# A graph layer on one core: its first four tiles with the remainder of x multiplied last, gate rows on another queue

## The edit

Projections g of the first four tiles are made in two sweeps: x_hi·w_hi and x_hi·w_lo first, all four x_lo·w_hi last. The first projections e go to banks tr[2] and tr[3]. The gate rows are loaded from GpSimd's queue, and turned between x's first two tiles. ScalarE rounds W_gcnb ahead of x's first tile; the remainder of W_gcnb is made on VectorE and no longer on GpSimd, and VectorE makes the four x remainders in one row, ahead of all four reductions. The matmuls on zeros are half as wide and twice as many (the last one not).

```diff
--- before.py
+++ after.py
@@ -32,7 +32,7 @@
     FIRST = PRO
     HEAD = 4
     LAST = TILES - 1
-    WARM = (7, 1, 1)
+    WARM = (14, 2, 1)
     PAIRS = TILES // 2
 
 
@@ -107,10 +107,10 @@
 
 
         def bank_g(t):
-            return acc_e[t % 2] if 2 <= t < HEAD else acc_g[t % 2]
+            return acc_e[t] if t < 2 else acc_g[t % 2]
 
         def bank_e(t):
-            return acc_g[t % 2] if t < 2 else acc_e[t % 2]
+            return tr[2 + t] if t < 2 else acc_e[t % 2]
 
         w_sa_in = sem("w_sa_in")
         w_gcnb_in = sem("w_gcnb_in")
@@ -208,10 +208,6 @@
         def _(sp):
 
             nc.sync.dma_start(x_in[:, 0], x_pairs[0]).then_inc(x_loaded[0], 16)
-            nc.sync.dma_start(gate_rows[0:2 * KC, :],
-                              Wa.rearrange("o (c p) -> (o c) p", p=P)).then_inc(gate_rows_in, 16)
-            nc.sync.dma_start(gate_rows[2 * KC:4 * KC, :],
-                              Wb.rearrange("o (c p) -> (o c) p", p=P)).then_inc(gate_rows_in, 16)
             nc.sync.dma_start(a_spread, a_sa.partition_broadcast(P)).then_inc(a_in, 16)
             for n in range(1, PAIRS):
                 if n >= 2:
@@ -248,6 +244,10 @@
             pool.wait_ge(ident_zero, 1)
             nc.gpsimd.affine_select(out=ident[:], in_=ident[:], compare_op=ALU.not_equal, fill=1.0, base=0,
                                     pattern=[[-1, P]], channel_multiplier=1).then_inc(ident_ready, 1)
+            nc.gpsimd.dma_start(gate_rows[0:2 * KC, :],
+                                Wa.rearrange("o (c p) -> (o c) p", p=P)).then_inc(gate_rows_in, 16)
+            nc.gpsimd.dma_start(gate_rows[2 * KC:4 * KC, :],
+                                Wb.rearrange("o (c p) -> (o c) p", p=P)).then_inc(gate_rows_in, 16)
             nc.gpsimd.memset(norm_consts[:, 0:1], EPS_NORM).then_inc(norm_consts_ready, 1)
             nc.gpsimd.memset(norm_consts[:, 1:2], -0.5).then_inc(norm_consts_ready, 1)
             pool.wait_ge(norm_consts_ready, 2)
@@ -271,9 +271,6 @@
                 nc.gpsimd.tensor_scalar(row[:, t % ROWS], row[:, t % ROWS], moments[:, t % ROWS, 0:1], rstd[:, t % 2],
                                         ALU.subtract, ALU.mult).then_inc(out_ready, 1)
 
-            pool.wait_ge(w_gcnb_hi, 1)
-            nc.gpsimd.tensor_tensor(w_lo[:, :, C_G:C_G + D], w_raw[:, :, C_G:C_G + D],
-                                    w_hi[:, :, C_G:C_G + D].bitcast(F32), ALU.subtract).then_inc(w_gcnb_lo, 1)
             pool.wait_ge(w_sa_hi, 1)
             nc.gpsimd.tensor_tensor(w_lo[:, :, 0:D], w_raw[:, :, 0:D], w_hi[:, :, 0:D].bitcast(F32),
                                     ALU.subtract).then_inc(w_sa_lo, 1)
@@ -303,6 +300,8 @@
                     pe.wait_ge(x_loaded[t // 2], LOADED)
                 if t >= PRO:
                     pe.wait_ge(xT_lo_ready, t - PRO + 1)
+                if HEAD + 2 <= t < HEAD + 4:
+                    pe.wait_ge(h_lo_ready, t - HEAD - 1)
                 if t == SPREAD_AT + 5:
                     pe.wait_ge(sl_spread, 1)
                 for k in range(KC):
@@ -311,76 +310,78 @@
                 last.then_inc(xT_tr, 1)
 
             def project_g(t):
-                begin_g(t)
-                end_g(t)
-
-            def begin_g(t):
+                leading_g(t)
+                multiply_lo(bank_g(t), t, C_G, G_COLS)
+                rest_g(t)
+
+            def leading_g(t):
                 pe.wait_ge(xT_hi_ready, t + 1)
-                if HEAD <= t < HEAD + 2:
-                    pe.wait_ge(h_lo_ready, t - HEAD + 1)
                 if t >= HEAD:
                     pe.wait_ge(y_lo_ready, t - 1)
                 if t == 0:
                     pe.wait_ge(w_gcnb_hi, 1)
                     pe.wait_ge(small_hi, 1)
                 multiply_hi(bank_g(t), xT_hi, t, C_G, G_COLS, True)
+
+            def rest_g(t):
                 pe.wait_ge(xT_lo_ready, t + 1)
-                multiply_hi(bank_g(t), xT_lo, t, C_G, G_COLS, False)
-
-            def end_g(t):
-                if t == 0:
-                    pe.wait_ge(w_gcnb_lo, 1)
-                    pe.wait_ge(gate_w_lo, 1)
-                multiply_lo(bank_g(t), t, C_G, G_COLS).then_inc(proj_g_done, 1)
+                multiply_hi(bank_g(t), xT_lo, t, C_G, G_COLS, False).then_inc(proj_g_done, 1)
 
             def project_e(t):
-                if t < HEAD:
-                    pe.wait_ge(y_lo_ready, t + 1)
+                if t < 2:
+                    pe.wait_ge(xT_lo_ready, t + 3)
+                elif t < HEAD:
+                    pe.wait_ge(y_lo_ready, t - 1)
                 else:
                     pe.wait_ge(h_lo_ready, t - 1)
                 if t == 0:
                     pe.wait_ge(w_sa_hi, 1)
                     pe.wait_ge(small_hi, 2)
                 multiply_hi(bank_e(t), xT_hi, t, 0, E_COLS, True)
-                multiply_hi(bank_e(t), xT_lo, t, 0, E_COLS, False)
                 if t == 0:
                     pe.wait_ge(w_sa_lo, 1)
                     pe.wait_ge(score_w_lo, 1)
-                multiply_lo(bank_e(t), t, 0, E_COLS).then_inc(proj_e_done, 1)
+                multiply_lo(bank_e(t), t, 0, E_COLS)
+                multiply_hi(bank_e(t), xT_lo, t, 0, E_COLS, False).then_inc(proj_e_done, 1)
 
             def multiply_hi(ps, xt, t, col, cols, first):
                 for k in range(KC):
-                    nc.tensor.matmul(ps[:, 0:cols], xt[:, t % PRO, k * P:(k + 1) * P], w_hi[:, k, col:col + cols],
-                                     start=(first and k == 0), stop=False)
+                    last = nc.tensor.matmul(ps[:, 0:cols], xt[:, t % PRO, k * P:(k + 1) * P],
+                                            w_hi[:, k, col:col + cols], start=(first and k == 0),
+                                            stop=(not first and k == KC - 1))
+                return last
 
             def multiply_lo(ps, t, col, cols):
                 for k in range(KC):
-                    last = nc.tensor.matmul(ps[:, 0:cols], xT_hi[:, t % PRO, k * P:(k + 1) * P],
-                                            w_lo[:, k, col:col + cols], start=False, stop=(k == KC - 1))
-                return last
+                    nc.tensor.matmul(ps[:, 0:cols], xT_hi[:, t % PRO, k * P:(k + 1) * P], w_lo[:, k, col:col + cols],
+                                     start=False, stop=False)
 
             def keep_busy(count):
                 for _ in range(count):
-                    nc.tensor.matmul(acc_g[1][:], e_hi[:, 0, 0:P], e_hi[:, 0, 0:4 * P], start=True, stop=True)
+                    nc.tensor.matmul(acc_g[1][:, 0:2 * P], e_hi[:, 0, 0:P], e_hi[:, 0, 0:2 * P], start=True, stop=True)
 
             pe.wait_ge(warm_ready, 1)
             keep_busy(WARM[0])
             pe.wait_ge(ident_ready, 1)
             transpose_x(0)
             keep_busy(WARM[1])
-            transpose_x(1)
             pe.wait_ge(gate_rows_in, 2 * LOADED)
             nc.tensor.transpose(tr[3][:, 0:4 * KC], gate_rows[:], ident[0:4 * KC, 0:4 * KC]).then_inc(gate_cols_tr, 1)
+            transpose_x(1)
             keep_busy(WARM[2])
-            begin_g(0)
-            begin_g(1)
+            leading_g(0)
+            leading_g(1)
             transpose_x(2)
-            end_g(0)
             pe.wait_ge(gate_w_lo, 1)
             transpose_x(3)
-            end_g(1)
-            project_g(2)
-            project_g(3)
+            pe.wait_ge(w_gcnb_lo, 1)
+            for t in range(2):
+                multiply_lo(bank_g(t), t, C_G, G_COLS)
+            for t in range(2, HEAD):
+                leading_g(t)
+                multiply_lo(bank_g(t), t, C_G, G_COLS)
+            for t in range(HEAD):
+                rest_g(t)
             project_e(0)
             transpose_x(4)
             project_e(1)
@@ -525,18 +526,16 @@
             nc.scalar.dma_start(w_raw[:, :, C_G:C_G + D],
                                 W_gcnb.rearrange("(k p) d -> p k d", p=P)).then_inc(w_gcnb_in, 16)
             nc.scalar.dma_start(w_raw[:, :, 0:D], W_sa.rearrange("(k p) d -> p k d", p=P)).then_inc(w_sa_in, 16)
-            split_x(0)
             act.wait_ge(w_gcnb_in, LOADED)
             nc.scalar.copy(w_hi[:, :, C_G:C_G + D], w_raw[:, :, C_G:C_G + D]).then_inc(w_gcnb_hi, 1)
+            split_x(0)
             split_x(1)
             act.wait_ge(w_sa_in, LOADED)
             nc.scalar.copy(w_hi[:, :, 0:D], w_raw[:, :, 0:D]).then_inc(w_sa_hi, 1)
-            split_x(2)
-            take_y(0)
-            split_x(3)
-            take_y(1)
-            take_y(2)
-            take_y(3)
+            for t in range(2, HEAD):
+                split_x(t)
+            for t in range(HEAD):
+                take_y(t)
             scale_node(0)
             take_h(0)
             split_x(4)
@@ -665,8 +664,7 @@
                 split_x(t + 2)
                 take_h(t)
 
-            nc.vector.memset(e_hi[:, 0].bitcast(F32), 0.0).then_inc(warm_ready, 1)
-            split_x(0)
+            nc.vector.memset(e_hi[:, 0, 0:2 * P].bitcast(F32), 0.0).then_inc(warm_ready, 1)
```

(15 more changed lines are left out.)

## The computation

```python
type_sum = adj @ x                                      # the same adj for a and b
attn_a = sigmoid(concat([type_sum, x], 1) @ Wa.T + ba)  # attn_b with Wb, bb
h = x @ W_sa
s_left, s_right = h @ a_sa[0, :256], h @ a_sa[0, 256:]
scores = s_left[:, None] + s_right[None, :]
e = where(adj != 0, exp(-leaky_relu(scores, 0.01)), 0.0)
x_a = (e / (sum(e, 1, keepdims=True) + 1e-05)) @ h
x_b = adj @ (x @ W_gcnb) + b_gcnb
x = layernorm(x + sigmoid(attn_a * x_a + attn_b * x_b))
```

## Baseline

| | |
|---|---|
| Time, median of 3 runs | 195.11 us (194.78 to 195.2) |
| Profiled execution: its own time | 195.09 us |
| Its span | 193.3 us |
| TensorE (PE) busy | 185.3 us, 96% |
| VectorE (DVE) busy | 159.9 us, 83% |
| ScalarE (ACT) busy | 143.2 us, 74% |
| GpSimd (POOL) busy | 53.3 us, 28% |
| Chain that ended last, by engine | PE 94%, DVE 3% |
| From 8 to 12 us: PE, DVE, ACT, POOL busy of 4.00 | 3.21, 3.97, 1.95, 2.48 |
| From 12 to 16 us: the same | 4.00, 3.11, 3.13, 0.33 |
| Granted TensorE clock from 0 to 32 us | 1.00 |

### Its profile

One profiled execution on the slowest core, in us unless ns is written; L12 is line 12 of the kernel. 1 busy time (PEld: TensorE's weight loads), 2 busy tenths in 40 slices (PEclk: granted clock), 3 DMA queues, 4 the chain that ended last, 5 costly groups with the idle time before them and its releaser, 6 DMA issues.

```text
span 193.3 us, 4345 instructions
## 1 busy us (share of the span) xinstructions
PE 185.3 (96%) x1519; PEld 183.0 (95%) x1519; DVE 159.9 (83%) x454; ACT 143.2 (74%) x343; POOL 53.3 (28%) x75
## 2 busy tenths in 40 slices
PE   7899999999999999999999999999999999999980
PEld 5699999999999999999999999999999999999970
DVE  1787887889999999888888888887988888887653
ACT  2558999999979788787878787878787878642320
POOL 1620011020232606151515142424222232323131
PEclk9999999999999999999999999999999999999996
DMA  5699699969999998939694949484925000000100
GB/s 174 208 202 227 148 204 148 88 109 178 186 271 184 137 157 134 192 61 142 107 187 75 180 67 178 79 169 79 146 54 109 31 0 27 3 31 0 31 27 27
DMA packets 41398, 22.97 MB, mean 119 GB/s; under 512 B 34312, under 2 KB 39072, under 8 KB 41376
## 3 DMA queue, kind: packets, MB, share of 16 engines
q1 hardware_dynamic: 38352, 12.99, 34.6%
q0 software_dynamic: 2480, 9.18, 28.9%
q10 hardware_dynamic: 544, 0.52, 0.8%
HBM read 20.58 MB, written 2.11 MB: 117 GB/s over the span
## 4 chain that ended last, share of the span: by engine, by line
PE 94%; DVE 3%; issue 0%; POOLq 0%; ACT 0%; POOL 0%
PE acc_e L446 16%; PE acc_g L422 16%; PE acc_e L439 16%; PE acc_e L441 15%; PE acc_g L425 15%; PE acc_e L353 4%; PE acc_g L353 4%; PE acc_e L358 2%; PE acc_g L364 2%; PE tr L309 2%; PE acc_g L358 2%; DVE e_full L680 1%; PE tr L454 1%; PE acc_g L420 1%; DVE e_lo L641 0%
## 5 line engine op out<-in xcount | busy, mean ns | idle before, releaser
L422 PE MATMUL acc_g<-y,adjT 128*128 128x260 f32 x256 | 64.3, 283 | 0.0
L439 PE MATMUL acc_e<-h,e_hi 128*128 128x258 f32 x256 | 62.3, 281 | 0.0
L441 PE MATMUL acc_e<-h,e_hi 128*128 128x256 f32 x240 | 60.0, 282 | 0.0
L425 PE MATMUL acc_g<-y,adjT 128*128 128x256 f32 x240 | 59.5, 280 | 0.0
L573 ACT CAST e_hi<-e_full 128x512 fp32r<-128x512 f32 x64 | 39.7, 621 | 26.5 <-PE acc_e L446 24.9
L555 ACT ACTIVATE expo<-sl_row,score_n 128x256 f32<-128x256 f32 x112 | 50.5, 499 | 0.0
L735 DVE TENSOR_TENSOR e_lo<-e_full,e_hi 128x512 fp32r<-128x512 f32 x64 | 44.0, 687 | 7.0 <-ACT e_hi L573 6.8
L422 PEld LDWEIGHTS acc_g<-y,adjT 128*128 128x128 f32 x256 | 48.2, 188 | 0.0
L439 PEld LDWEIGHTS acc_e<-h,e_hi 128*128 128x128 f32 x256 | 47.7, 190 | 0.0
L425 PEld LDWEIGHTS acc_g<-y,adjT 128*128 128x128 f32 x240 | 45.4, 189 | 0.0
L441 PEld LDWEIGHTS acc_e<-h,e_hi 128*128 128x128 f32 x240 | 45.1, 188 | 0.0
(11 more groups left out here) (89 smaller groups left out, 226.4 us busy)
## 6 DMA issues: line engine op xcount, KB each, us to landing
adj_in<-in_adj_dram POOLq DMA_DIRECT2D x16, 512.0 KB, 6.0
x_in<-in_x_dram SPq DMA_DIRECT2D x8, 256.0 KB, 4.4
out_dram<-row SPq DMA_DIRECT2D x16, 128.0 KB, 1.7
sl_row<-sl_dram POOLq DMA_DIRECT2D x1, 768.0 KB, 7.0
w_raw<-in_L_gnn_W_gcnb_dram ACTq DMA_DIRECT2D x1, 256.0 KB, 4.0
w_raw<-in_L_gnn_W_sa_dram ACTq DMA_DIRECT2D x1, 256.0 KB, 4.2
expo<-in_L_gnn_a_sa_dram SPq DMA_DIRECT2D x1, 256.0 KB, 4.8
adj_turned<-adj_in SPq DMA_TRANSPOSE x16, 5.0
```

The costliest lines, as they stand in the source:

```text
L422: last = nc.tensor.matmul(ps_g[:, 0:D + 4], blk, y[:, j, HI_PASS_G], start=(j == 0), stop=(j == TILES - 1))
L425: last = nc.tensor.matmul(ps_g[:, FEAT], blk, y[:, j, LO_PASS], start=False, stop=False, skip_group_check=True)
L439: nc.tensor.matmul(ps_e[:, 0:D + 2], blk, h[:, j, HI_PASS_E], start=(j == 0), stop=False)
L441: nc.tensor.matmul(ps_e[:, FEAT], blk, h[:, j, LO_PASS], start=False, stop=False, skip_group_check=True)
```

## Forecast, written ahead of the run

Before the first projection e, VectorE was taken as the bound. Its chain of about 4.6 us from 5.7 put projection e near 10.6, not 11.39; counting 0.7 us gained gave 194.4 us, range 193.8 to 195.2.

## Timing with the edit

The edit cost 1.4% of the run time.

The changed kernel took 197.69 us (median of six runs, 197.36 to 198.73) against 195.09 us before, also the median of six: ratio 1.0141, 95% interval 1.0131 to 1.0151. It is slower by 2.6 us; 194.4 us had been forecast.

A forecast was written before the change was run, and what follows sets the result against it.

The forecast's parts named there:

- on a queue without x ahead I expect about 5.3: Start of the kernel: gate rows, turned at 5.93 us before, expected about 5.3 on GpSimd's queue, so VectorE starts at 5.7.
- The strongest way to the other side: Gate rows land late on GpSimd's queue, near 7.5 us; projection e about 0.9 us late, 196.0 us; slower: chance 0.13.
- the prediction's own steps: From gate rows to projection e: rows about 5.3, VectorE starts 5.7, score columns rounded near 10.4, projection e near 10.6 us.
- 0.7 us were counted: Whole run: first projection e 0.8 us earlier, VectorE's later y and h work somewhat less, so 0.7 us gained.
- 10.6 had been forecast: First projection e: starts near 10.6 us and not 11.39, 0.8 us less, after score columns rounded near 10.4.
- not at 5.7: VectorE's start on the gate columns: claimed at 5.7 us, with the gate rows expected at about 5.3.
- 4.6 had been summed: VectorE from the gate columns: small operations 0.35, W_gcnb 0.69, four remainders 1.65, four reductions 1.9; about 4.6 us.
- not 1.9: VectorE's four reductions ahead of the score columns: claimed to take 1.9 us with their reads.
- reached the end nearly whole, as forecast: From the first projection e on, TensorE runs without a wait, so gains before it should reach the end.

## Looking back

### Why the prediction was wrong

**The main cause.** Moving two loads of 2 KB each from SyncE's queue to GpSimd's made them land at about 8.0 us, where they had been there by 5.6 to 5.9 at the latest. With that one move undone the changed kernel took 194.31 us instead of 197.69; with that one move alone the kernel before took 197.31 us instead of 195.09. All else in the change, taken together, gains 0.8 us.

**The step that failed: "on a queue without x ahead I expect about 5.3".** The argument was that the loads had stood behind x's first pair in SyncE's queue, and that an empty queue would be quicker. They came at about 8.0 us. The step read the queue and not what the queues share. Nor did the row that it rested on show a landing: before it turned the gate rows at 5.93 us TensorE waited for nothing that the profile shows, so they may have been there earlier. In the changed kernel the loads of a_sa and of x's second pair are issued on SyncE at 1.24 and 1.74 us, and W_sa on ScalarE at 1.24, 256 KB each and all ahead of the second gate load at 2.48 us. From 3 to 7 us the DMA engines moved 374, 243, 348 and 353 GB/s in one microsecond after the other, and of the gate rows' 64 packets only one had moved by 6.0 us. With these loads held back until the gate rows were in, the second gate load landed 2.3 us after its issue instead of 5.5. On SyncE's queue they had stood ahead of a_sa and of x's second pair; the move gave that place away. Whether the lost place or GpSimd's queue beside large loads decided is not shown, since no run had the gate rows on SyncE's queue behind those loads. A late issue was not it: put first in GpSimd's program, the loads were issued at 1.26 and 2.03 us, close to the 1.24 and 1.69 us on SyncE's queue, and still were not used before 7.78 us. Nor did VectorE hold them up, which in the changed kernel did nothing from 1.12 to 8.26 us.

The Trainium skill, in "DMA: Bandwidth & Descriptors", section "Specifications", puts the first byte at about 1 us on GpSimd's path and 0.6 us on the other. The nearest the runs come is 1.8 us or more from issue to the first packets with the other loads held, and 4.2 us beside them, so the difference of 0.4 us between the paths is not what decided here. The same page, in "Queues, rings and completion order", says that each DMA engine takes turns, packet by packet, between the queues that have work for it; by that a small load should soon get its turn. The trace doesn't show it: with fewer loads beside them these packets moved from 3.5 us on, and with all of them only one had by 6.0 us. Whether their descriptors were late or their turn was, no row tells, and it stays open. So does which of the held loads does it: they were held together.

**The size of the step.** The strongest way to the other side was named rightly: gate rows late on this queue, ahead of all VectorE work. Its landing, 7.5 us, was near the 8.0 that came; its time of 196.0 us was too small, and slower got a chance of only 0.13. It counted only the shift of VectorE's chain, and added that up too small. By the prediction's own steps (0.4 us from landing to VectorE's start, 4.6 for its chain, 0.2 to projection e) a landing at 7.5 us puts projection e at 12.7 us, 1.3 later than before and not 0.9, and the time near 196.4 us. With TensorE kept busy through the wait the kernel took 196.50 us.

**The term that was not in the sum: TensorE's clock.** The gate rows now stood between x's first two tiles, so TensorE had nothing to do from 5.6 to 8.0 us. Its granted clock then fell to 0.50, the 1.2 GHz level, from about 9.2 to about 12.6 us, and two matmuls of 260 columns started every 0.43 us instead of every 0.24. With ten more matmuls on zeros in the wait the granted clock read 1.00 behind it and such pairs started every 0.24 us; the gate rows came no earlier, and the kernel took 196.50 us and not 197.69: about 1.2 us of the loss is the clock. The Trainium skill says in "TensorE: Matmul & The Clock Gate", part 1, that the clock of an idle TensorE is gated to half; the trace agrees with the half, 0.50, but shows it only from about 9.2 us on, when TensorE was at work again, and reads 1.00 in the wait itself. Together: 2.2 us for the late rows, 1.2 us for the clock, less 0.8 us gained. These are differences between measured times, and so add up to the 2.6 us.

**What was right, and where it was luck.** The gain was the size forecast: 0.7 us were counted, and with the gate rows back on SyncE's queue it was 0.8. VectorE's reductions take 0.41 us each in the changed kernel, where the two beside GpSimd's subtraction had taken 0.90 and 1.49 us. With only the queue changed, that subtraction was over when they began, and they took 0.41 to 0.42 us in the old order too, which points to GpSimd's work beside them as what had stretched them.

With the gate rows back on SyncE's queue projection e started at 10.65 us where 10.6 had been forecast and 11.39 was measured before, and the time was 194.31 us where 194.4 had been forecast. That this came so close is in part luck, for two errors offset each other. VectorE began on the gate columns at 5.96 us and not at 5.7. From there to the rounding of the score columns, at 10.33 us, it took 4.37 us where 4.6 had been summed: the four reductions took 1.49 us and not 1.9, while a wait of 0.58 us for ScalarE's rounded x stood in no term. In the changed kernel, beside a slow TensorE, the same chain took 4.63 us.

What is won or lost ahead of the first projection e reached the end nearly whole, as forecast: its start moved by +2.4, −0.7 and +1.5 us in the changed kernel, with the gate rows back on SyncE's queue, and with the wait filled; the span moved by +2.3, −0.8 and +1.4 us.

### What to carry to other kernels

A queue of its own need not protect a small load that much waits for: here large loads on the other queues kept it back by more than 2 us. A place in a queue where the load is known to land in time, here behind one large load and ahead of the next, is not to be given up for an empty queue without a look at the trace. Before an order is changed so that an engine's first work hangs on one load, look up when that load's packets move beside the others. And a wait on TensorE can cost twice, for itself and for the slower clock behind it; here cheap matmuls in the wait brought the second part back.

### What was not expected of the hardware

Two loads of 2 KB took 5.4 and 5.5 us from issue to landing on GpSimd's queue at the start of the kernel, and 2.8 and 2.3 us with the large loads held back. A wait of 2.4 us on TensorE was followed by some 3.4 us at the lower clock.

The granted clock in the records can miss such a stretch. With the gate rows issued first on GpSimd it reads 1.00 from 8 to 12 us, and yet the pairs of matmuls start 0.43 us apart, as at the lower level (start, duration, engine, line):

```profile
11.45 0.64 PE L349 MATMUL acc_g<-w_hi,e_hi 128*128 128x260 f32 x2
11.88 0.64 PE L356 MATMUL acc_g<-w_lo,e_hi 128*128 128x260 f32 x2
...
13.99 0.64 PE L349 MATMUL acc_g<-w_hi,e_lo 128*128 128x260 f32 x4
...
14.47 0.40 PE L349 MATMUL tr<-w_hi,e_hi 128*128 128x258 f32 x2
```

Only from 13.99 us on do such pairs start every 0.24 us, where the changed kernel's profiled execution was back at that pace by 12.6 us. The first took 198.02 us and the second 197.36, so the length of the slow stretch may be what spreads the times of these kernels; no run shows it further. The start of the kernel is another such stretch. There 14 matmuls of 256 columns on zeros took 3.35 us, 0.24 us each, which is the time of a pair of 260 columns at the upper level; the granted clock reads 1.00 all the same. In the kernel before, seven matmuls of 512 columns on zeros took 3.36 us at the same pace, also under a reading of 1.00. The row of the changed kernel:

```profile
1.18 3.35 PE L361 MATMUL acc_g<-e_hi 128*128 128x256 f32 x14 [1.18 <-DVE e_hi L667]
```

The spacing of equal matmuls is the surer sign.
